# Graph layer on one core: a 26th chunk of edges on TensorE, edge counting in fives, bias additions spread

### What is the reference?

```python
h = relu(layernorm(x))
msgs = h[dst] @ Wd + h[src] @ Ws + edge_weight[:, None] * ww + bm
agg = segment_max(msgs, dst, num_segments=n)       # 0 where a node has no edge
hidden = relu(h @ W1a + agg @ W1b + b1)
return x + hidden @ W2 + b2
```

### What does the change do?

The first part of the edges gets 26 chunks, so the gathered part has 728 columns, 182 slots, 26 passes without a rest. Chunk 0 no longer counts edges: the sign blocks go in fives into chunks 1 to 20, the last four into chunk 21, and none into chunks 22 to 25. A chunk's 49 tiles are taken in five parts of at most 10 instead of four of at most 13. Pass 24 now makes the tiles of chunk 25, and the last pass holds the scan of chunk 25. The seven additions of `b2` to `xs`, which stood together ahead of the last full pass, come one behind each slot of the last pass, the seventh behind the last slot.

```diff
--- before.py
+++ after.py
@@ -22,7 +22,7 @@
 CH = -(-N_EDGES // (P * 32)) * 32
 NE = P * CH
 EW = G * P
-CHUNKS = 25
+CHUNKS = 26
 NB = CHUNKS * EW
 JB = NB // P
 JA = CH - JB
@@ -32,7 +32,8 @@
 RING = 14
 NS = NT + 1
 NH = CH // H
-BLOCKS = 4
+BLOCKS = 5
+COUNTED = -(-NH // BLOCKS) + 1
 ROUND = 1.5 * 2.0 ** 23
 TG = 7
 NTG = NT // TG
@@ -46,7 +47,7 @@
 HUGE = 2.0 ** 127
 EPS = 1e-5
 OPS = 2 * G
-assert NT == SLOTS * SLOTS and NH == BLOCKS * (CHUNKS + 1) and CHUNKS % 2 == 1 and LOOPS == CHUNKS + 1 and REST == 1
+assert NT == SLOTS * SLOTS and CHUNKS % 2 == 0 and LOOPS == CHUNKS and REST == 0 and COUNTED == 22
 assert PER_LOOP >= HS * TG and UG <= G and NT % TG == 0 and NUG % 2 == 1 and NTG == 7
 
 
@@ -519,14 +520,15 @@
             for s in range(HS):
                 act.wait_ge(h_kept[s], 16 * groups_in(s))
             for c in range(CHUNKS + 1):
-                signs(BLOCKS * c, 0, c == 0)
-                signs(BLOCKS * c + 1, 1, c == 0)
+                blocks = range((c - 1) * BLOCKS, min(NH, c * BLOCKS)) if c else range(0)
+                for b in blocks[0:2]:
+                    signs(b, b % 2, b < 2)
                 if c:
                     keep_rows_of(c - 1, (c - 1) % 2, c == 1)
-                    if c + 1 < CHUNKS:
+                    if c + 1 < CHUNKS and c + 1 >= 2:
                         load_chunk(act, c + 1, (c + 1) % 2)
-                signs(BLOCKS * c + 2, 0)
-                signs(BLOCKS * c + 3, 1)
+                for b in blocks[2:]:
+                    signs(b, b % 2)
                 if c < NTG:
                     turn_h(c)
 
@@ -806,14 +808,15 @@
             with dve.Fori(1, 4) as k:
                 edge_pass(2 * k, 0, k + 1, turn_p=2 * k - 1)
                 edge_pass(2 * k + 1, 1, k + 2, turn_p=2 * k)
-            with dve.Fori(4, CHUNKS // 2) as k:
+            with dve.Fori(4, CHUNKS // 2 - 1) as k:
                 edge_pass(2 * k, 0, k + 1)
                 edge_pass(2 * k + 1, 1, k + 2)
-            edge_pass(CHUNKS - 1, 0, 0, made=False)
-            for g in range(NTG):
-                add_b2(g)
+            edge_pass(CHUNKS - 2, 0, CHUNKS // 2)
             for s in range(SLOTS // 2):
                 edge_slot(LOOPS - 1, s)
+                add_b2(s)
+                if s == 1:
+                    scan_chunk(CHUNKS - 1, 1, True)
 
             dve.wait_ge(signs_used, NH)
             nc.vector.tensor_copy(count_a[:, :], ps_count).then_inc(count_step, 1)
@@ -835,8 +838,10 @@
             nc.vector.tensor_copy(ct[:, 0:1], runT[:, (CHUNKS - 1) % 2, EW - 1:EW]).then_inc(carry_from_b, 1)
 
             for s in range(SLOTS // 2, SLOTS):
-                edge_slot(LOOPS - 1, s)
-            edge_slot(LOOPS, 0, last=True)
+                edge_slot(LOOPS - 1, s, last=s == SLOTS - 1)
+                if s < SLOTS - 1:
+                    add_b2(s)
+            add_b2(SLOTS - 1)
 
 
             def onehots(g, slot, n):
@@ -991,42 +996,41 @@
                     last = nc.tensor.transpose(ps_rows[half][:, j, :], runT[:, half, j * P:(j + 1) * P], ident[:, :])
                 last.then_inc(turned, 1)
 
-            QUARTER = -(-NT // BLOCKS)
-
-            def chunk(c, half, arrivals, first=False, p=None):
+            PART = -(-NT // BLOCKS)
+
+            def chunk(c, half, arrivals, first=False, p=None, blocks=BLOCKS):
+
                 if not (isinstance(c, int) and c < 2):
 
                     pe.wait_ge(scanned, c - 1)
                 pe.wait_ge(rows_in[half], 48 * arrivals)
                 nc.tensor.matmul(ps_pick[half], ww_b[0:1, :], w_row[:, half, :], start=True, stop=False)
                 for k in range(BLOCKS):
-                    pick_tiles(c, half, range(k * QUARTER, min(NT, (k + 1) * QUARTER)), first)
-                    if not first:
-                        sum_signs(c * BLOCKS + k, k % 2)
+                    pick_tiles(c, half, range(k * PART, min(NT, (k + 1) * PART)), first)
+                    if k < blocks:
+                        sum_signs((c - 1) * BLOCKS + k, (k + 1 - half) % 2, isinstance(c, int) and c == 1 and k == 0,
+                                  isinstance(c, int) and (c - 1) * BLOCKS + k == NH - 1)
                     if k == 1 and not first:
                         turn_chunk(c - 1, 1 - half, isinstance(c, int) and c == 1)
-                if first:
-                    for k in range(BLOCKS):
-                        sum_signs(k, k % 2, k == 0)
                 if p is not None:
                     p_group(p, isinstance(p, int) and p == 0)
 
             pe.wait_ge(ww_in, 16)
-            chunk(0, 0, 1, first=True)
+            chunk(0, 0, 1, first=True, blocks=0)
             pe.wait_ge(weights_in, 16 * WEIGHTS)
             chunk(1, 1, 1, p=0)
             with pe.Fori(1, 4) as i:
                 chunk(2 * i, 0, i + 1, p=2 * i - 1)
                 chunk(2 * i + 1, 1, i + 1, p=2 * i)
-            with pe.Fori(4, CHUNKS // 2) as i:
+            with pe.Fori(4, COUNTED // 2 - 1) as i:
                 chunk(2 * i, 0, i + 1)
                 chunk(2 * i + 1, 1, i + 1)
-            chunk(CHUNKS - 1, 0, CHUNKS // 2 + 1)
-            sum_signs(NH - 4, 0)
-            sum_signs(NH - 3, 1)
-            turn_chunk(CHUNKS - 1, 0)
-            sum_signs(NH - 2, 0)
-            sum_signs(NH - 1, 1, final=True)
+            chunk(COUNTED - 2, 0, COUNTED // 2)
+            chunk(COUNTED - 1, 1, COUNTED // 2, blocks=NH - (COUNTED - 2) * BLOCKS)
+            with pe.Fori(COUNTED // 2, CHUNKS // 2) as i:
+                chunk(2 * i, 0, i + 1, blocks=0)
+                chunk(2 * i + 1, 1, i + 1, blocks=0)
+            turn_chunk(CHUNKS - 1, 1)
             pe.wait_ge(count_step, 1)
             nc.tensor.matmul(ps_shifted, shift_m[:, :], count_a[:, :], start=True, stop=True).then_inc(shifted, 1)
             pe.wait_ge(sel_made, 2)
```

### Where does the old version spend its time?

One profiled execution on the slowest core, in us unless ns is written; L12 is line 12 of the kernel. 1 busy time (PEld: TensorE's weight loads), 2 busy tenths in 40 slices (PEclk: granted clock), 3 DMA queues, 4 the chain that ended last, 5 costly groups with the idle time before them and its releaser, 6 DMA issues.

```text
span 1074.5 us, 22115 instructions
## 1 busy us (share of the span) xinstructions
PE 956.0 (89%) x5152; PEld 479.4 (45%) x5250; DVE 840.1 (78%) x3075; ACT 518.4 (48%) x1814; POOL 797.2 (74%) x839
## 2 busy tenths in 40 slices
PE   7596999999999999999999999999999999600587
PEld 6343444444444444444444444444444444300355
DVE  7585888879878888797987978878887688664675
ACT  5456544654466345653366434664356524715022
POOL 6676777777777777777777777777777777777674
PEclk9798999999999999999999999999999999855699
DMA  7622444444434443444344543444434443423233
GB/s 287 197 57 71 133 131 111 121 130 140 111 121 139 131 125 114 131 140 131 119 125 126 149 130 102 138 131 139 124 111 136 121 133 108 130 86 110 64 107 99
DMA packets 79502, 134.57 MB, mean 125 GB/s; under 512 B 18491, under 2 KB 32443, under 8 KB 79396
## 3 DMA queue, kind: packets, MB, share of 16 engines
q0 software_dynamic: 24992, 51.23, 19.4%
q1 hardware_dynamic: 34246, 63.56, 16.5%
q10 hardware_dynamic: 20158, 18.80, 6.2%
HBM read 69.31 MB, written 61.00 MB: 121 GB/s over the span
## 4 chain that ended last, share of the span: by engine, by line
PE 72%; POOL 9%; DVE 7%; issue 6%; DMA 3%; ACT 1%; DVEq 1%; POOLq 0%; SPq 0%
PE ps L980 66%; POOL gath L397 5%; POOL gath L416 3%; PE ps L1001 2%; PE ps L969 2%; DVE runm L734 1%; DVE gath L726 1%; DVE hot L699 1%; PE ps L991 1%; DMA gath<-m_tab,last_i 1%; PE ps L961 1%; DMA gath<-q_tab,src_idx 1%; DVE arena L565 1%; POOL gath L381 1%; DVE xs L795 1%
## 5 line engine op out<-in xcount | busy, mean ns | idle before, releaser
L397 POOL DMA_INDIRECT gath<-q_tab,src_idx x732 | 726.7, 993 | 238.5 <-issue 202.7
L980 PE MATMUL ps<-hot,arena 128*128 128x512 bf16 x3577 | 808.7, 381 | 9.9 <-DVE hot L699 4.6
L980 PEld LDWEIGHTS ps<-hot,arena 128*128 128x128 bf16 x3675 | 355.0, 98 | 440.1 <-issue 19.4
L699 DVE TENSOR_SCALAR hot<-code 128x512 bf16<-128x512 bf16 x1225 | 299.1, 301 | 71.2 <-PE ps L980 66.0
L497 ACT ACTIVATE a_sign<-a_row,minus_a 128x128 bf16<-128x128 f32 x832 | 322.1, 387 | 55.9 <-issue 44.0
L726 DVE SCALAR_TENSOR_TENSOR gath<-ww_b,w_sb,gath 128x128 f32<-128x128 f32 x732 | 237.2, 343 | 89.4 <-DMA gath<-q_tab,src_idx 55.7
L734 DVE SCALAR_TENSOR_TENSOR runm<-runm,keep,gath 128x128 f32<-128x128 f32 x731 | 251.9, 345 | 23.0 <-issue 2.4
L499 ACT ACTIVATE b_sign<-b_row,dst_sb 128x50 bf16<-128x50 f32 x832 | 267.4, 321 | 0.0
L508 ACT COPY turned_rows<-ps 128x512 f32<-128x512 f32 x25 | 14.7, 586 | 326.5 <-PE ps L991 311.8
L416 POOL DMA_INDIRECT gath<-m_tab,last_i x49 | 47.0, 959 | 19.6 <-issue 12.5
L969 PE MATMUL ps<-b_sign,a_sign 128*128 128x50 bf16 x832 | 38.4, 186 | 21.0 <-ACT b_sign L499 21.0
(11 more groups left out here) (114 smaller groups left out, 360.5 us busy)
## 6 DMA issues: line engine op xcount, KB each, us to landing
m_tab<-runm SPq DMA_DIRECT2D x183, 256.0 KB, 2.3
gath<-q_tab,src_idx POOLq DMA_INDIRECT x732, 2.8
m_tab<-turned_rows ACTq DMA_DIRECT2D x25, 256.0 KB, 2.7
src_rows<-in_src_dram ACTq DMA_DIRECT2D x23, 256.0 KB
keep_rows<-keep_tab ACTq DMA_DIRECT2D x23, 256.0 KB
xs<-in_x_dram SPq DMA_DIRECT2D x7, 448.0 KB, 7.8
hT<-runm SPq DMA_DIRECT2D x7, 448.0 KB, 3.9
q_tab<-pm SPq DMA_DIRECT2D x7, 448.0 KB, 3.9
```

The costliest lines, as they stand in the source:

```text
L397: pool.indirect_dma_start(gath[:, s, j, :], None, q_tab, bass.IndirectOffsetOnAxis(src_idx[:, k:k + 1], 0)).then_inc(last_gathered[j] if n ...
L699: nc.vector.tensor_scalar(hot[:, place, :], code[:, :], float(t), None, ALU.is_equal).then_inc(hot_made, 1)
L980: last = nc.tensor.matmul(ps_pick[half], pieces[:, t, k, :], hot[:, place, :], start=False, stop=t == NT - 1 and k == 2)
```

### How long did it take before?

| what | value |
|---|---|
| time, median of 3 runs | 1076.13 us (1075.47 to 1077.09) |
| the profiled execution, its own time | 1077.16 us |
| its span in the trace | 1074.5 us |
| TensorE matmul busy | 956.0 us (89%) |
| VectorE busy | 840.1 us (78%) |
| GpSimd busy | 797.2 us (74%) |
| ScalarE busy | 518.4 us (48%) |
| chain that ended last | PE 72%, POOL 9%, DVE 7%, issue 6%, DMA 3% |
| two chunks in the middle of the kernel | 68.35 us (like matmuls of the chain at 482.89 and 551.24 us) |
| TensorE busy from 960 to 1000 us | 1.40 us, GpSimd 28.98 us |

### What was predicted before the run?

GpSimd's row of gathers was taken to set the end. Minus 7.5 us for two early breaks and 5.1 for four gathers, against losses of 0.5, 0.3 and 0.5, gave minus 11.3 us: 1065.0 us, range 1062.0 to 1071.5.

### What happened to the run time?

Faster: a run takes 0.9% less time than it did.

| | before | after |
|---|---|---|
| time, median of 6 runs | 1077.31 us | 1067.65 us (1066.29 to 1069.06) |
| ratio | | 0.991, 95% interval 0.9897 to 0.9923 |
| span of the profiled execution | 1074.5 us | 1065.8 us |
| TensorE busy | 956.0 us | 985.5 us |
| VectorE busy | 840.1 us | 856.0 us |

A forecast was written before the change was run, and what follows sets the result against it.

The forecast's parts named there:

- What sets the end: Whole kernel: GpSimd's row of gathers, at 1.25 to 1.3 us a gather, sets the end, though TensorE is busiest.
- The main cause: Start of the kernel: with signs out of chunk 0, the gathers' waits of 5.49 and 2.61 us go, minus 7.5 us.
- The four gathers: GpSimd's row: 728 gathers instead of 732, at 1.27 us each, give minus 5.1 us.
- its 34 us of TensorE: 26th chunk: about 34 us of TensorE run beside gathers with 35 us to go, costing only friction, 0.5 us.
- The step that failed: Early chunks: a fifth block of signs lengthens each by 0.2 us and may bring back 0.5 us of slot waits.
- the way in which the kernel might become slower: Third sign block late after the copy of turned rows: 2 us in each of 21 chunks, about 1085 us; slower 0.05.
- The step that was mis-sized: Last pass: bias additions between the last slots cost some 0.3 us.
- the losses: Against the gain: 0.5 us friction of one-hot tiles, 0.3 us bias additions, 0.5 us renewed waiting for slots.
- the added one-hot tiles: 26th chunk: friction of its 49 one-hot tiles with the gathers, 0.5 us as an estimate.

### Why was the prediction right in its outcome and wrong in three terms?

**What sets the end.** The prediction took the row of gathers on GpSimd for the limit, not TensorE, the busiest engine. That held: TensorE got 29.5 us more work and the kernel became 9.7 us faster (1077.31 to 1067.65 us, ratio 0.991, interval 0.9897 to 0.9923), with the last gather 9.9 us earlier (996.13 to 986.26).

**The main cause.** Most of the gain is the counting that left chunk 0. In the kernel before, TensorE ended the matmuls that pick chunk 0's rows and stood 4.15 and 3.63 us for the sign matrices of the edge counting; VectorE stood 8.98 us for TensorE, freed two slots of the gathers' ring late, and the gathers waited 5.49 and 2.61 us. With this one step made alone the kernel took 1066.71 us against 1077.2, a gain of 10.5 us, and both waits were 0.30. The prediction had put 7.5 us on it, the waits alone. In the two traces the row gained 9.3 us from its first to its 57th gather: the waits' 7.5 us, and shorter gathers, two among them that had taken 1.48 and 1.53 us behind the second break and were now ordinary. From the 57th to the 673rd the durations added up to 1.3 us less (602.7 against 604.1), while the row had begun 0.7 us later and lost 0.4 us in its last stretch: the last gather came 9.5 us earlier. The part beyond the waits was not foreseen, and its cause was not tried. Nor did the prediction count that TensorE's waits had been followed by a granted clock of 0.50 (from 91.0 to 93.3 us), with 9.87 us for 38 matmuls that took 8.58 us at 1.00.

**The four gathers.** Predicted 5.1 us; the 26th chunk alone, with counting and additions as before, gained 5.0 us (1072.18 us). That its 34 us of TensorE would run beside gathers also held.

**The step that failed: what counting in five sign blocks a chunk, not four, would give back.** Predicted 0.2 us more for each early chunk and 0.5 us of waits of the gathers for slots in all. The 0.2 us held (36.03 us a chunk against 35.83, once the waits for signs were gone); the waits for slots came to 4.0 us: gaps of 2.06, 1.48 and 1.37 us at 226.61, 299.23 and 311.84. The prediction had this very mechanism, a chunk's third block late because ScalarE copies turned rows and issues loads first, but held it for the way in which the kernel might become slower, with 2 us a chunk. It happened in every one of the 21 chunks that count, with 8.8 us in all, 0.4 us each. With the third block made ahead of the copy these waits and the gaps were gone and the kernel took 1058.84 us, 8.8 us less than the change. Of the 9.6 us by which the last gather came earlier there, 3.7 belong to the stretch with the gaps, 2.2 to the last stretch, where the additions hit fewer gathers, 2.1 to shorter gathers in the middle, and 1.5 to a row that began earlier for a reason that the edit does not touch.

**The step that was mis-sized: the additions.** Predicted 0.3 us, without a reason. Their price is another: a gather that starts in the first part of an addition ends 0.82 us behind the addition's end, so it takes up to 1.87 us and not 0.94. Spread, the seven additions hit six gathers, the last one too; in a row, before, four. Put back in a row in the changed kernel they hit three, and it took 1065.48 us, 2.2 us less; the intervals of the two ratios overlap (0.9873 to 0.9906, and 0.9897 to 0.9923), but in the trace the first gather from `m_tab`, with which the last part begins, started 2.1 us earlier (991.68 against 993.75). The Trainium skill, "SBUF — State Buffer", section "SBUF: two separate sides", says that VectorE and GpSimd share one pair of ports, which goes whole to the operation that starts first while the other blocks, and that a VectorE operation with two inputs in SBUF takes part in this only against a GpSimd operation that reads SBUF. The trace agrees for a gather behind an addition: the addition reads `xs` and `b2` from SBUF, the gather its indices, and the gather at 986.26 us, 0.10 behind the start of an addition, took 1.81 us. In the other order it does not show the blocking: in the kernel with the third block ahead, the gather at 955.23 us, 0.24 ahead of an addition, took 0.95 us, and the addition its usual 1.08. That the ports are the cause is not shown by a run.

**The sum.** The first two parts, measured alone, give 10.5 + 5.0 = 15.5 us (intervals 9.6 to 13.2 and 3.3 to 7.0 us). The change gave 9.7, so some 5.8 us went back: 2.2 to the spread additions, and the remaining 3.6 agree with the 4.0 us of gaps that the fives brought. This adds up runs made apart and is an estimate. The forecast of 1065.0 us came near 1067.65 partly by luck: the gain of the first step was put 3.0 us too low and the losses, 1.3 us in the forecast with 0.5 for the added one-hot tiles, 4.5 us too low, and the two errors went against each other.

**Left open.** Between the end of the last gather from `q_tab` and the first from `m_tab` lie 4.95 us before and 5.69 after, with 5.6 to 5.9 in every kernel with 26 chunks and 5.30 where only the counting was moved; what the 0.7 us is was not tried. The shorter gathers in the middle, too, were followed in traces alone.

### What carries over to other kernels?

Look for the engine whose instructions follow each other at one pace from start to end, and list the gaps that are longer than its usual one: those are the gain on offer, and the busiest engine may be another. Follow each gap back through the engines to the first wait, here TensorE for signs at the end of chunk 0. When work moves into smaller portions, compare for each portion when its input can be ready with when it is now wanted, and take a small shortfall times the number of portions for a cost, not for a risk: here 0.4 us in each of 21 chunks, of which the limiting row lost 4.0 us, all of it where a chunk took longer than the row's 28 gathers.

### What did the runs show of the hardware?

- A gather of 0.94 us became 1.61 to 1.87 us when it started in the first 0.3 us of a float32 addition of two SBUF tensors on VectorE, and ended 0.82 us behind the addition's end. It was not lengthened when it had started first (0.95 us with the addition 0.24 us behind it), and nor was that addition (1.08 us). So the same seven additions lengthened six, four, three or two gathers, by where they fell.
- Shorter operations of VectorE do the same on a smaller scale. In the changed kernel, from 130 to 930 us, all 206 gathers that took more than 1.0 us had started during a one-hot tile, the operation that makes its codes, or one of the two operations on messages; the 116 that started while VectorE ran nothing took 0.94 to 0.96 us. Two gathers of the kernel before, the first started during a one-hot tile, the second during a scan of a chunk:

```profile
479.72 0.28 DVE L699 TENSOR_SCALAR hot<-code 128x512 bf16<-128x512 bf16 x1
481.08 1.27 DVE L766 TENSOR_TENSOR_SCAN runT<-keep_rows,runT,ps 128x512 f32<-128x512 f32 x1
...
479.79 1.02 POOL L397 DMA_INDIRECT gath<-q_tab,src_idx  x1 [0.30 <-issue]
481.12 0.94 POOL L397 DMA_INDIRECT gath<-q_tab,src_idx  x1 [0.30 <-issue]
```

- In that stretch 239 of 623 gathers took more than 1.0 us before, 220 of 623 with the counting moved alone, 206 of 621 in the changed kernel, and 191 of 625 with the third block ahead. So gathers were shorter where fewer of them started during such an operation; no run changed this alone.
- After waits of 4.15 and 3.63 us TensorE's granted clock was 0.50 from 91.0 to 93.3 us, and 1.00 again from 103.2 us; without these waits it stayed at 1.00.
